# Two attention stages of a six-stage kernel: score tiles per head instead of per three units, and two products of a causal attention joined

## The edit

Stage 1: scores get four banks (0 to 3) and the four groups of one head are issued together; transposed scores get three banks (4 to 6) and go in groups of three units, four steps later, twice in every third step; values go four units together, into bank 7. The transposes that used bank 7 now take turns in the two rings of banks. The buffer of exponentials grows from 6 to 8, and two weight tiles move so that it can lie over them. Stage 5: two products of 128 columns that use the same weights become one of 256, in the scores and in the transposed scores.

```diff
-        RU, LAG = 3, 6
-        ROUNDS0 = -(-NU // RU) + LAG + 2
+        SB, TB, TLAG = 4, 3, 4
+        HEADS0 = B * NH
+        STEPS0 = HEADS0 + TLAG + 4
...
-        PB = 6
+        PB = 8
...
+        def groups_T(h):
+            done, todo = max(0, NQ * (h - TLAG) // TB), max(0, NQ * (h - TLAG + 1) // TB)
+            if h == HEADS0 + TLAG:
+                todo += 1
+            return [range(TB * n, min(TB * n + TB, NU)) for n in range(done, todo) if TB * n < NU]
...
             # scores(u)
-                if u >= RU:
-                    pe.wait_ge(a0_max, u - RU + 1)
+                if s_slot[u] >= SB:
+                    pe.wait_ge(a0_max, s_slot[u] - SB + 1)
...
             # scores_T(u)
-                pe.wait_ge(a0_qm_ready, x + 1)
-                if u >= RU:
-                    pe.wait_ge(a0_probs, u - RU + 1)
+                pe.wait_ge(a0_probs, max(q_slot[x], t_slot[u] - TB) + 1)
...
-            for r in range(ROUNDS0):
-                for t in mem_tiles(r):
+            for h in range(STEPS0):
+                for u in units_of(h):
+                    scores(u)
+                for x in outputs_at(h):
+                    outputs(x)
+                for t in mem_tiles(h):
                     memory_dots(t)
-                for i in range(RU):
-                    for u in round_units(r)[i:i + 1]:
-                        scores(u)
-                    for u in round_units(r - LAG)[i:i + 1]:
+                for x in queries_at(h):
+                    max_rows(x)
+                groups = groups_T(h)
+                for group in groups[:1]:
+                    for u in group:
                         scores_T(u)
-                for x in chunks_ending(r - LAG - 2):
-                    outputs(x, r)
-                for u in round_units(r - LAG - 1):
+                for u in units_of(h - TLAG - 1):
                     values(u)
-                for x in chunks_ending(r - 1):
-                    max_rows(x, r)
+                for group in groups[1:]:
+                    for u in group:
+                        scores_T(u)
...
             # stage 5, scores
-                    pe.matmul(s_bank[:, P:S], x4_qA[r, c, b * S + P:b * S + S], x4_km[r, c, b * S:b * S + P],
-                              start=False, stop=False)
-                    pe.matmul(s_bank[:, S:PW], x4_qA[r, c, b * S + P:b * S + S], x4_km[r, c, b * S + P:b * S + S],
+                    pe.matmul(s_bank[:, P:PW], x4_qA[r, c, b * S + P:b * S + S], x4_km[r, c, b * S:b * S + S],
                               start=False, stop=True).then_inc(x4_scores, 1)
...
             # stage 5, transposed scores
-                    pe.matmul(t_bank[:, 0:P], x4_km[r, c, b * S:b * S + P], q[:, 0:P], start=False, stop=False)
-                    pe.matmul(t_bank[:, P:S], x4_km[r, c, b * S:b * S + P], q[:, P:S], start=False, stop=False)
+                    pe.matmul(t_bank[:, 0:S], x4_km[r, c, b * S:b * S + P], q[:, 0:S], start=False, stop=False)
```

More of the change, by code:

```diff
@@ L158, in build @@
         MW = DKV + 1
-        a0_wq = wk("a0_wq", [P, DC, QW])
-        a0_wk = wk("a0_wk", [P, DC, QW])
         a0_wv = wk("a0_wv", [P, DC, DKV])
@@ L172, in build @@
         a0_neg = wk("a0_neg", [P, QC, N])
+        a0_wq = wk("a0_wq", [P, DC, QW])
+        a0_wk = wk("a0_wk", [P, DC, QW])
         neg_end, arena_at[0] = arena_at[0], neg_at
-        PB = 6
+        PB = 8
         a0_pT = wk("a0_pT", [P, PB, 2 * S])
@@ L179, in build @@
         a0_den = wk("a0_den", [P, NT, NQ])
-        a0_ri = wk("a0_ri", [P, ST * NQ, HC])
+        a0_ri = wk("a0_ri", [P, 2, ST * NQ, HC])
         a0_o = wk("a0_o", [P, 2, ST * NQ, HC * DH])
@@ L195, in build @@
         a0_max = sem("a0_max")
-        a0_qm_blocks = sem("a0_qm_blocks")
-        a0_qm_ready = sem("a0_qm_ready")
         a0_scores_T = sem("a0_scores_T")
@@ L201, in build @@
         a0_oT_ready = sem("a0_oT_ready")
-        a0_o_blocks = sem("a0_o_blocks")
-        a0_o_read = sem("a0_o_read")
         a0_o_added = sem("a0_o_added")
@@ L210, in build, with units_of, queries_at, outputs_at @@
         end_of = first_of[1:] + [NU]
-        RU, LAG = 3, 6
-        ROUNDS0 = -(-NU // RU) + LAG + 2
[L214 to L221, removed]
+        SB, TB, TLAG = 4, 3, 4
+        HEADS0 = B * NH
+        STEPS0 = HEADS0 + TLAG + 4
+        last_head = [end // NQ - 1 for end in end_of]
+        def units_of(h):
+            return range(NQ * h, NQ * h + NQ) if 0 <= h < HEADS0 else range(0)
+        def groups_T(h):
[3 more added lines that the diff above has]
+            return [range(TB * n, min(TB * n + TB, NU)) for n in range(done, todo) if TB * n < NU]
+        def queries_at(h):
+            return [x for x in range(len(CHUNKS)) if last_head[x] == h - 1]
+        def outputs_at(h):
+            return [x for x in range(len(CHUNKS)) if last_head[x] == h - TLAG - 2]
+        def mem_tiles(h):
+            return range(3 * h - 3, min(3 * h, NT)) if 1 <= h <= 3 else range(0)
+        s_slot, o_slot, t_slot, q_slot = {}, {}, {}, {}
+        for h in range(STEPS0):
+            for u in units_of(h):
+                s_slot[u] = len(s_slot) + len(o_slot)
+            for x in outputs_at(h):
+                o_slot[x] = len(s_slot) + len(o_slot)
+            for x in queries_at(h):
+                q_slot[x] = len(t_slot) + len(q_slot)
+            for group in groups_T(h):
+                for u in group:
+                    t_slot[u] = len(t_slot) + len(q_slot)
         PROJ = {n: i + 1 for i, n in enumerate(
@@ L286, in scores @@
                 r = slice(GR * g, GR * g + GR)
-                if u >= RU:
-                    pe.wait_ge(a0_max, u - RU + 1)
+                if s_slot[u] >= SB:
+                    pe.wait_ge(a0_max, s_slot[u] - SB + 1)
                 for st in range(ST):
-                    ins = pe.matmul(bank[u % RU][:, st * S:(st + 1) * S],
+                    ins = pe.matmul(bank[s_slot[u] % SB][:, st * S:(st + 1) * S],
                                     a0_qA[r, c, b * S + st * P:b * S + (st + 1) * P],
@@ L297, in memory_dots, with max_rows @@
                     pe.wait_ge(a0_elu_ready, 1)
-                if t >= 3:
-                    pe.wait_ge(a0_mem_read, t - 2)
+                if t >= 2:
+                    pe.wait_ge(a0_mem_read, t - 1)
                 for c in range(QC):
-                    ins = pe.matmul(bank[3 + t % 3][:, 0:NQ * MW], a0_elu[:, c, t * P:(t + 1) * P], a0_mem[:, c, :],
+                    ins = pe.matmul(bank[6 + t % 2][:, 0:NQ * MW], a0_elu[:, c, t * P:(t + 1) * P], a0_mem[:, c, :],
                                     start=(c == 0), stop=(c == QC - 1))
                 ins.then_inc(a0_memdot, 1)
-            def max_rows(x, r):
+            def max_rows(x):
                 b, c, nh = CHUNKS[x]
[L307 to L312, removed]
+                pe.wait_ge(a0_max, s_slot[end_of[x] - 1] + 1)
+                if q_slot[x] >= TB:
+                    pe.wait_ge(a0_probs, q_slot[x] - TB + 1)
                 for st in range(ST):
-                    ins = pe.transpose(bank[7][:, st * P:(st + 1) * P], a0_qtok[:, b * ST + st, c * P:(c + 1) * P],
-                                       ident[:, :])
-                ins.then_inc(a0_qm_blocks, 1)
+                    ins = pe.transpose(bank[SB + q_slot[x] % TB][:, st * P:(st + 1) * P],
+                                       a0_qtok[:, b * ST + st, c * P:(c + 1) * P], ident[:, :])
+                ins.then_inc(a0_scores_T, 1)
             def scores_T(u):
@@ L321, in scores_T @@
                 r = slice(GR * g, GR * g + GR)
-                pe.wait_ge(a0_qm_ready, x + 1)
-                if u >= RU:
-                    pe.wait_ge(a0_probs, u - RU + 1)
-                else:
+                pe.wait_ge(a0_probs, max(q_slot[x], t_slot[u] - TB) + 1)
+                if u < TB:
                     pe.wait_ge(a0_mem_read, NT)
                 for tc in range(ST):
-                    ins = pe.matmul(bank[3 + u % RU][:, tc * S:(tc + 1) * S],
+                    ins = pe.matmul(bank[SB + t_slot[u] % TB][:, tc * S:(tc + 1) * S],
                                     a0_km[r, HC * c + hl, b * S + tc * P:b * S + (tc + 1) * P],
@@ L335, in values @@
                 b, c, nh = CHUNKS[x]
-                pe.wait_ge(a0_probs, u + 1)
+                pe.wait_ge(a0_probs, t_slot[u] + 1)
                 if hl == 0 and g == 0 and x:
@@ L339, in values @@
                 for tc in range(ST):
-                    ins = pe.matmul(bank[6][GR * g:GR * g + GR, 0:S], a0_vx[:, b * ST + tc, HC * c + hl, :],
+                    ins = pe.matmul(bank[7][GR * g:GR * g + GR, 0:S], a0_vx[:, b * ST + tc, HC * c + hl, :],
                                     a0_pT[:, u % PB, tc * S:(tc + 1) * S],
@@ L343, in values, with outputs @@
                 ins.then_inc(a0_out, 1)
-            def outputs(x, r):
+            def outputs(x):
                 pe.wait_ge(a0_oT_ready, x + 1)
```

(82 more changed lines are left out.)

## The computation

```python
# stage 1 (L0_attn): 4 query groups x 8 heads of width 8, one K and V per head
scores = einsum('bsqhd,bthd->bqhst', qh, kh) * scale
a_dot  = einsum('bqhst,bthd->bsqhd', softmax(scores), vh)
sigma_q = elu(q.reshape(b, s, 4, 64))
a_mem  = sigma_q @ memory / (sigma_q @ memory_norm)
out    = a_dot * (1 - w) + a_mem * w
...
# stage 5 (L1_xattn): 16 heads of width 16, causal
scores = einsum('bhqd,bhkd->bhqk', qh, kh) * inv_sqrt_d
scores = where(causal, scores, finfo.min)
out    = einsum('bhqk,bhkd->bhqd', softmax(scores), vh).reshape(b, sq, H) @ Wout.T
```

## The kernel as it stood

| | |
|---|---|
| median of 3 runs | 2362.94 us (2359.46 to 2395.15) |
| the profiled execution's own time | 2358.6 us |
| its span | 2356.9 us |
| TensorE busy | 1965.6 us, 83% |
| VectorE busy | 1326.2 us, 56% |
| ScalarE busy | 1027.9 us, 44% |
| mean granted TensorE clock | 0.907 |

### Its profile

One profiled execution on the slowest core, in us unless ns is written; L12 is line 12 of the kernel. 1 busy time (PEld: TensorE's weight loads), 2 busy tenths in 40 slices (PEclk: granted clock), 3 DMA queues, 4 the chain that ended last, 5 costly groups with the idle time before them and its releaser, 6 DMA issues.

```text
span 2356.9 us, 73126 instructions
## 1 busy us (share of the span) xinstructions
PE 1965.6 (83%) x30016; PEld 1480.4 (63%) x30016; DVE 1326.2 (56%) x3271; ACT 1027.9 (44%) x2064; POOL 551.4 (23%) x776
## 2 busy tenths in 40 slices
PE   6998219769889889898998898998899878899874
PEld 4665106557677677677777777777777763577642
DVE  3654674446656756656656656666567532243367
ACT  3345102344554544545545545545545522133344
POOL 3100100033233233233233233333332310010023
PEclk8999558869999999999999999999999968999788
DMA  3000101100000000000000000000000001000000
GB/s 71 1 2 20 55 0 40 41 2 0 14 6 7 20 0 7 20 0 7 20 0 7 20 0 7 20 0 7 20 0 7 0 2 37 0 1 2 1 0 18
DMA packets 50313, 28.26 MB, mean 12 GB/s; under 512 B 27166, under 2 KB 49486, under 8 KB 50254
## 3 DMA queue, kind: packets, MB, share of 16 engines
q1 hardware_dynamic: 50254, 27.43, 4.3%
HBM read 26.37 MB, written 1.05 MB: 12 GB/s over the span
## 4 chain that ended last, share of the span: by engine, by line
PE 55%; DVE 22%; issue 12%; ACT 9%; POOL 1%; DMA 0%; DVEq 0%; ACTq 0%; POOLq 0%; SPq 0%
DVE arena L1579 8%; PE bank L1141 5%; PE bank L1120 4%; PE bank L1061 3%; PE bank L1078 3%; PE bank L290 3%; PE bank L1293 2%; PE bank L1310 2%; PE bank L743 2%; PE bank L340 2%; ACT L1323 2%; PE bank L1109 2%; PE bank L1259 2%; PE bank L1270 2%; PE bank L1286 2%
## 5 line engine op out<-in xcount | busy, mean ns | idle before, releaser
L1579 DVE SCALAR_TENSOR_TENSOR arena<-arena 128x256 f32<-128x256 f32 x672 | 329.9, 539 | 5.7
L1498 POOL TENSOR_TENSOR arena<-arena,quadrant 128x1024 f32<-128x1024 f32 x33 | 66.0, 2001 | 594.4 <-DVE arena L1599 594.4
L1120 PE MATMUL bank<-arena 128*128 128x128 f32 x1024 | 152.3, 294 | 18.4 <-ACT arena L1393 18.4
L1091 PEld LDWEIGHTS bank<-arena 32*32 32x32 f32 x8448 | 85.8, 106 | 125.9 <-issue 125.9
L1091 PE MATMUL bank<-arena 32*32 32x16 f32 x8448 | 96.9, 181 | 65.7 <-DVE arena L1599 63.1
L1349 ACT ACTIVATE arena<-bank 128x256 f32<-128x256 f32 x224 | 88.7, 396 | 135.7 <-PE bank L1070 68.9
L1120 PEld LDWEIGHTS bank<-arena 128*128 128x128 f32 x1024 | 129.9, 199 | 24.6 <-ACT arena L1393 21.5
L1440 ACT ACTIVATE arena<-bank 128x384 f32<-128x384 f32 x99 | 48.7, 492 | 197.7 <-PE bank L1286 115.7
L1657 DVE TENSOR_TENSOR res<-res,bank 128x512 f32 (+1 forms) x34 | 23.4, 687 | 181.4 <-PE bank L1141 181.4
L475 DVE TENSOR_REDUCE arena<-bank 128x2 f32<-128x512 f32 x128 | 80.8, 686 | 68.6 <-PE bank L290 68.5
L1078 PE MATMUL bank<-g_wg,arena 128*128 128x384 f32 x256 | 118.9, 596 | 0.0
(11 more groups left out here) (366 smaller groups left out, 4792.6 us busy)
## 6 DMA issues: line engine op xcount, KB each, us to landing
g_wv<-in_g_wv SPq DMA_DIRECT2D x8, 384.0 KB, 3.6
g_wg<-in_g_wg SPq DMA_DIRECT2D x8, 384.0 KB, 4.2
g_wo<-in_g_wo SPq DMA_DIRECT2D x8, 384.0 KB, 3.2
arena<-in_f_w SPq DMA_DIRECT2D x3, 704.0 KB
m_wi<-in_m_wi SPq DMA_DIRECT2D x16, 128.0 KB, 2.2
g_wk<-in_g_wk SPq DMA_DIRECT2D x16, 96.0 KB, 2.4
g_wq<-in_g_wq SPq DMA_DIRECT2D x16, 96.0 KB, 2.6
m_stage<-in_m_wgT SPq DMA_DIRECT2D x8, 176.0 KB
```

What stands on the lines that cost most here:

```text
L1091: ins = pe.matmul(bank[0][r, u * 16:(u + 1) * 16].rearrange("p (b s) -> p b s", s=s), Am[r, u, BLK * q:BLK * q + BLK], TT_c[r, u, :].rearr ...
L1120: ins = pe.matmul(bank[dst + st][:, h * P:(h + 1) * P], src[:, h // 2, st * P:(st + 1) * P], kM[:, h, st * P:(st + 1) * P], start=True, st ...
L1579: ins = dve.scalar_tensor_tensor(y[:, m, :], x[:, m, tap:tap + S], cwb[:, m0 + m, tap:tap + 1], y[:, m, :], ALU.mult, ALU.add)
```

## Measured

The kernel now needs 8.6% more time.

| | before | after |
|---|---|---|
| median | 2373.11 us (2359.46 to 2395.15, 4 runs) | 2574.42 us (2567.81 to 2576.14, 4 runs) |
| ratio after / before | | 1.0864, interval 1.0787 to 1.0941 |
| span of the profiled execution | 2356.9 us | 2566.1 us |
| mean granted TensorE clock | 0.907 | 0.862 |
| stage 1, start of the last values product | 226.5 us | 227.5 us |

The change makes the kernel 8.6% slower. The two stages it edits don't show it: stage 1 ends where it did, and stage 5 is shorter, 133.3 us from its first key product to its last values product against 144.2. The 220 us were lost in stage 4 (1786.9 us against 1567.3), a loop of 32 iterations in which no line differs.

A forecast was written before the change was run, and what follows sets the result against it. The prediction took TensorE to bound the loops of stages 1 and 5, with room on VectorE. From 2362 us it subtracted 11 us for stage 1 and 18 us for stage 5: 2333 us, 8 in 10 between 2308 and 2354 us.

The forecast's parts named there:

- 2362 - 11 - 18: Whole kernel: 2362 us before, less 11 us saved in stage 1 and 18 us in stage 5, gives 2333 us.
- the other side: Stages 1 and 5: waits for ScalarE and row maxima lose 19 us, stage 5 gains nothing if columns set pace; 2381 us.
- Stage 1, 11 us saved: Stage 1: a head falls from 4.2 to 3.85 us, 0.35 us saved on each of 32 heads.
- scores of four units on four row groups pass in about 1 us: Stage 1: after the change a head's scores run on four groups in 0.98 us.
- values on four column groups (0.9): Stage 1: a head's values take 0.9 us of the 3.85 us expected after the change.
- Stage 5, 18 us saved: Stage 5: 16 chunks save 1.3 us each, 21 us, of which 18 us remain after returning waits.
- the number of records costs and not the columns: Stage 5: about 0.08 us a record whatever its columns; the change drops a third of the records.
- the 21: Stage 5: 21 us saved by shorter blocks of scores and transposed scores over 16 chunks, before waits.
- a few us come back as waits for the exponentials: Stage 5: waits for exponentials take back part of the 21 us, which leaves 18 us.
- the range that was given: Whole kernel: time between 2308 and 2354 us, held at 8 in 10.

## Looking back

### Why the prediction was wrong: the loss lies in a stage that the sum left out

2333 us were predicted, 2574.42 measured, with 2373.11 before in the same comparison.

**The main cause.** The change takes 125 stand-alone waits out of TensorE's program ahead of stage 4, so the body of stage 4's loop (1617 instructions, 64 bytes each) slides from seven to eight blocks of 16 KB. Each of the 31 repeats then fetches nine blocks again, the body's eight and, as we read it, the one behind: 319 code packets instead of 42. TensorE stands about 3 us at the head of each repeat, 97.7 us in all, and works on at a lower granted clock (0.88 instead of 0.96 in that loop). Stage 4 takes 1786.9 us instead of 1567.3. This is shown from both sides: with 70 instructions that do nothing put in front, the changed kernel took 2342.25 us and 40 packets; with 110 of them in front, the kernel before took 2532.19 us (one run) and 322 packets; with 40, which leave its loop in the same seven blocks, it took 1.0025 times its own time. The Trainium skill, "Runtime: NRT & Kernel Launch", section "Instruction fetch mechanics", says that a taken branch to code outside a window of two blocks forces a fetch before work goes on. The wait ahead of the loop's first product agrees with the fetch, but not with the size of the window: before the change the same branch goes back over more than six blocks, and no packet follows it.

**The step that failed** is the sum, "2362 - 11 - 18": it put the stages whose lines the diff doesn't touch at no change, without a reason, and stage 4 is one of them and lost 220 us. Nothing among the ways to the other side held it either; the one that was named, 2381 us, dealt with waits inside stages 1 and 5. The profile of before had the sign that was missed: 42 code packets of 16 KB for a program whose loop iterates 32 times, thus a loop that stays on the chip, beside a diff that changes how many instructions stand ahead of it.

**Stage 1, 11 us saved.** That scores of four units on four row groups pass in about 1 us was right (16 records in 1.17 us, 12 transposed ones in 1.15 us). The stage still ended where it did, at 227.5 us instead of 226.5, and over its 24 middle heads a head took 4.8 us both before (forecast 4.2) and after (forecast 3.85). The term that failed is "values on four column groups (0.9)". The values of a head need, in two steps of three, an exponential of the group that was issued just ahead of them, and the block took up to 2.17 or 2.27 us instead of 1.09. With the values one step later stage 1 ended 15 us earlier, and a middle head took 4.3 us. The output transposes, issued straight behind four scores into the same ring of four banks, waited up to 0.84 us for a row maximum and up to 0.96 us for ScalarE's copy of the values; moved behind the transposed scores as well, they let the stage end another 10.7 us earlier, in part because the clock kept its higher level to that end, and a middle head took 4.1 us. The prediction's other side named a wait for ScalarE, rightly, but put it on the groups of transposed scores and not on the values.

**Stage 5, 18 us saved.** The forecast held that the number of records costs and not the columns, and put 21 us on the shorter blocks and 3 us on waits that come back. With this edit alone the kernel took 2347.36 us, 0.9935 of before, and its loop, first scores to last values, 109.5 us instead of 121.0, 11.5 us less. The direction was right: the columns are the same, and the scores of a chunk went from 1.9 to 1.0 us. But that is nearly half for a third fewer records, so the count alone doesn't give the size either. TensorE's busy time in the loop fell by 22.7 us, close to the 21. The term that was mis-sized is "a few us come back as waits for the exponentials": its idle time rose by 11.2 us, and the waits were others. The transposes behind the scores now wait up to 0.77 us for a row maximum, 9.2 us over the loop where there had been no such wait, since the scores are through before VectorE has read the first of them.

With the loop back in seven blocks the two edits come to 2342.25 us, inside the range that was given. That is in part luck: stage 1 gave nothing of its 11 us and stage 5 about 11 of its 18, and 19 runs of the kernel before spread over 45 us (2348.92 to 2393.89). What was wrong by 220 us was what the range left out.

### What to carry to other kernels

Before a change of the instruction count ahead of a long loop, count the loop's body on that engine in blocks of 16 KB from the start of its program, and look at the page's line of instruction packets: if they grow by a whole number per iteration, place the code before anything else is judged. Waits that are satisfied already, put into an idle stretch at the start, move it at no cost that shows: 80 of them, 40 instructions, gave 1.0025 (interval 0.9975 to 1.0075). And in a ring that several kinds of work share, ask of each block what in the step just issued it needs: issuing four units together makes their block short, but whoever comes next waits for the first reader.

### What the runs showed of the hardware

- A loop body of TensorE that touches seven blocks of 16 KB runs 32 times with no code fetched after the first pass (40 to 42 packets for the whole program); one that touches eight brings some 280 packets more, nine a repeat (319 against 40 in the changed kernel without and with the 70 instructions, 322 against 42 in the kernel before with 110 and with 40). The loops that stayed began 36, 91 and 131 instructions into a block, those that didn't 201 and 222; by the count the border is near 175, and no run came closer to it.
- The wait for code was about 3 us an iteration, but the loss was 4.4 us (140 us over 32) with one placement and 6.9 us (220 us over 32) with another. The first products after the wait ran at a granted clock of 0.50, where TensorE had been at 1.00 before it stood still for 3 us. The Trainium skill, "TensorE: Matmul & The Clock Gate", section "HAM oscillation — how this bites in real kernels", tells of waits for data that recur in every tile and bring the clock down each time. The trace here agrees, with a wait for code in their place: the clock stood at its lower level behind it in 27 of 31 repeats, in the kernel before with 110 instructions in front in 30 of 31.
- Products of 128 f32 columns on four row groups of 32 rows took 0.08 us a record (24 in 1.9 us); with half of the records 256 columns wide, 16 records took 1.0 us, 0.06 each, for the same columns.
